# First stage of a fused attention and expert kernel: two products ahead of the means, two small products out of the search, thresholds early, masks of -1 and 0

**Profiler page.** The page is one execution under the profiler, slowest core; times in us unless marked ns, Lnnn a source line. Parts: engine busy times, 40 slices in busy tenths (PEclk is TensorE's granted clock), DMA queues, the critical chain, the costliest instruction groups (busy, mean ns, idle before and its releaser), DMA issues. The chain is left out here.

```text
span 628.7 us, 12275 instructions; the slowest of 8 cores (617.2 to 628.7 us)
## 1 busy us (share of the span) xinstructions
PE 555.5 (88%) x4579; PEld 218.2 (35%) x4579; DVE 490.3 (78%) x835; ACT 402.0 (64%) x779; POOL 164.6 (26%) x224
## 2 busy tenths in 40 slices
PE   1877868899999889999999999999948899899993
PEld 0523541122223222322223232233214456466652
DVE  3488779989899887999899999994137886886555
ACT  1443110079888876999899999997867588342222
POOL 8233007201220120122012220111023676422221
PEclk9999885579999997999999999999989899999998
DMA  8422920223357484454433554420031000000000
GB/s 218 124 81 84 135 45 15 48 40 62 55 90 163 95 180 84 75 98 86 80 65 57 85 89 74 70 44 10 6 109 61 1 2 1 0 2 35 0 1 33
DMA packets 31872, 40.90 MB, mean 65 GB/s; under 512 B 8707, under 2 KB 22405, under 8 KB 31686
## 3 DMA queue, kind: packets, MB, share of 16 engines
q1 hardware_dynamic: 31174, 39.50, 30.9%
q10 hardware_dynamic: 640, 0.64, 0.5%
HBM read 31.05 MB, written 4.59 MB: 57 GB/s over the span
## 5 line engine op out<-in xcount | busy, mean ns | idle before, releaser
L888 DVE TENSOR_REDUCE mx<-s 128x1 f32<-128x1024 f32 x256 | 297.3, 1218 | 22.9 <-PE s L1010 21.1
L866 ACT ACTIVATE pt<-s 128x512 f32<-128x512 f32 x512 | 272.4, 600 | 42.0 <-PE s L1026 39.1
L1010 PE MATMUL s<-ka,qa 64*128 64x512 f16 x512 | 170.8, 411 | 6.6 <-DVE mx L888 3.3
L1026 PE MATMUL s<-qa,ka 64*128 64x512 f16 x512 | 162.7, 389 | 9.4 <-issue 7.7
L1052 PE MATMUL acc<-pt,v 128*32 128x256 f32 x2048 | 165.7, 396 | 0.8
L1026 PEld LDWEIGHTS s<-qa,ka 64*128 64x128 f16 x512 | 36.2, 93 | 116.1 <-ACT pt L866 81.2
L1052 PEld LDWEIGHTS acc<-pt,v 128*32 128x32 f32 x2048 | 41.1, 108 | 102.0 <-ACT pt L866 61.8
L795 POOL TENSOR_TENSOR mb<-mfull,down 128x8 f16<-128x8 f32 x16 | 3.2, 202 | 219.5 <-DVE mfull L892 219.5
L1345 ACT ACTIVATE sg<-gu 128x512 f32<-128x512 f32 x32 | 19.1, 597 | 60.2 <-PE gu L1628 59.0
L1282 POOL TENSOR_TENSOR h_lo<-hh,h_hi 128x512 f16<-128x512 f32 x32 | 37.1, 1160 | 71.4 <-ACT h_hi L1333 71.4
L1501 DVE TENSOR_TENSOR hh<-sg,gu 128x512 f32<-128x512 f32 x32 | 21.9, 686 | 37.3 <-issue 32.8
(11 more groups left out here) (268 smaller groups left out, 607.6 us busy)
## 6 DMA issues: line engine op xcount, KB each, us to landing
qa<-s_q SPq DMA_DIRECT2D x96, 128.0 KB, 3.9
ka<-s_k SPq DMA_DIRECT2D x96, 64.0 KB, 4.1
qa<-em SPq DMA_DIRECT2D x254, 16.0 KB, 1.8
gu_w<-in_xt SPq DMA_DIRECT2D x4, 512.0 KB, 8.9
s_k<-parts SPq DMA_DIRECT2D x8, 256.0 KB, 2.3
gu_w<-in_gate SPq DMA_DIRECT2D x1, 1920.0 KB, 13.2
gu_w<-in_up SPq DMA_DIRECT2D x1, 1920.0 KB, 13.1
down_w<-in_down SPq DMA_DIRECT2D x1, 1920.0 KB, 8.7
```

The costliest lines, as they stand in the source:

```text
L866: nc.scalar.activation(pt[:, tile % PTS], s2[:, entry % RINGS], ACT.Exp, scale=1.0 / SCORE_UNIT).then_inc(s2_free, 1)
L888: nc.vector.reduce_max(mx[:, h % TINY, tq, half:half + 1], s1[:, entry % 2].rearrange("p a k -> p (a k)"), AX_X).then_inc(s1_free, 1)
L1010: mm = nc.tensor.matmul(s1[:, entry % 2, w % 2], qa[0:ROWS, h % 2, kc, tq * P:(tq + 1) * P], ka[0:ROWS, h % 2, kc * CHUNK:(kc + 1) * CHUNK ...
L1026: nc.tensor.matmul(s2[:, entry % RINGS], ka[ROWS:P, h % 2, k * P:(k + 1) * P], qa[ROWS:P, h % 2, k // 4, c * CHUNK:(c + 1) * CHUNK], start ...
```

**Old kernel.**

- time before, 3 runs: 661.63 us median (626.11, 661.63, 667.62)
- profiled execution: time: 630.54 us
- profiled execution: span of the slowest core: 628.7 us
- spans of the eight cores: 617.2 to 628.7 us
- busy, share of the span: TensorE 88%, VectorE 78%, ScalarE 64%, GpSimd 26%
- first stage: 0 to about 94.5 us
- in it, 0 to 20 us: TensorE busy 7.14, VectorE 4.88, DMA share 0.86, granted clock 1.00
- 40 to 60 us (search): TensorE busy 13.91, VectorE 16.52, ScalarE 7.71, granted clock 1.00
- 60 to 80 us (search): TensorE busy 16.16, VectorE 15.51, ScalarE 3.29, granted clock 0.83
- 80 to 100 us (end of the stage, first head): TensorE busy 14.01, VectorE 14.38, ScalarE 2.39, granted clock 0.80

**Reference program.**

```python
# per batch and head (16 heads of 16 features), 64 blocks of 32 tokens
Qh, Kh, Vh = (Qb.mean(2), Kb.mean(2), Vb.mean(2))
low = einsum('bnd,bmd->bnm', Qh, Kh) * SCALE
row_max = low.max(-1, keepdims=True)
norm = low - row_max + band * 5000.0          # band: |i - j| <= 1
top_vals, idx = top_k(norm.reshape(Bm, n * n), 256)     # per head: the 256 chosen pairs of blocks
thresh = top_vals[:, -1]
hi_mask = norm >= thresh
# chosen pairs: exact attention, with the maximum per query; all others: attention on the block means
low_attn = exp(low - row_max - 10000.0 * hi_mask) * BLK
x = layernorm(x + attention(x)); x = layernorm(x + experts(x) + shared(x))
```

**Change tried.** Two of the first four half products stay ahead of the means and two go behind them, so four follow the means. The last chunk of tokens comes in two DMAs, each with its own block sums. The block values are computed right behind the means' products, and the own maxima behind the last product before the search. The fillers therefore begin with a half product; their number falls from 35 to 33, the number of counts. Constants of the threshold are formed inside the search (j = 2, 3, 4), and two dependent steps stand behind the last sum instead of six. The mask in memory holds -1 and 0 instead of -32768 and 0, is made from `ge` and the ties, and is scaled where it is copied out of PSUM and in the halo rows.

```diff
--- before.py
+++ after.py
@@ -129,7 +129,7 @@
         ps_m = ctx.enter_context(nc.psum_tensor("ps_m", [P, 2, CHUNK], F32))
         w_in, wv_in, small_in, search_in = sem("w_in"), sem("wv_in"), sem("small_in"), sem("search_in")
-        xt_in = [sem(f"xt_in{k}") for k in range(KCH)]
+        xt_in = [sem(f"xt_in{k}") for k in range(KCH + 1)]
         xq_in = [sem(f"xq_in{k}") for k in range(QCH)]
         bias_ready, blocks_summed = (sem(n) for n in ("bias_ready", "blocks_summed"))
         means_ready, means_copied, qbd_ready, lows_ready, norm_ready = (
@@ -155,7 +155,7 @@
         EXPONENTS = (127, 64, 32, 16, 8, 4, 2, 1)
         MANTISSA = 23
         COUNTS = 2 + len(EXPONENTS) + MANTISSA
-        EARLY, AFTER_MEANS, BEFORE_SEARCH = 4, 6, 8
+        EARLY, AFTER_MEANS, BEFORE_SEARCH = 2, 6, 8
         TIES = COUNTS
         own_max_at = ps_v[:, 0, 0:QT * HEADS]
         halo_at = ps_v[:, 1, 0:HALVES * HALO]
@@ -164,8 +164,10 @@
         with nc.Block() as block:
             @block.sync
             def _(sp):
-                for k in range(KCH):
+                for k in range(KCH - 1):
                     sp.dma_start(xt[:, k], t["xt"][k]).then_inc(xt_in[k], 16)
+                for a in range(HALVES):
+                    sp.dma_start(xt[:, KCH - 1, a], t["xt"][KCH - 1][:, a]).then_inc(xt_in[KCH - 1 + a], 16)
                 sp.dma_start(search[:], t["search"]).then_inc(search_in, 16)
                 sp.dma_start(wv[:], t["wv"]).then_inc(wv_in, 16)
                 sp.dma_start(bv_all[:], t["bv"].to_broadcast([P, D])).then_inc(wv_in, 16)
@@ -325,10 +327,14 @@
             @block.vector
             def _(dve):
-                for k in range(KCH):
+                for k in range(KCH - 1):
                     dve.wait_ge(xt_in[k], 16)
                     nc.vector.reduce_sum(xsum[:, :, k * KT:(k + 1) * KT],
                                          xt[:, k].rearrange("p a (n t) -> p a n t", t=BLK), AX_X).then_inc(blocks_summed, 1)
+                for a in range(HALVES):
+                    dve.wait_ge(xt_in[KCH - 1 + a], 16)
+                    nc.vector.reduce_sum(xsum[:, a, (KCH - 1) * KT:], xt[:, KCH - 1, a].rearrange("p (n t) -> p n t", t=BLK),
+                                         AX_X).then_inc(blocks_summed, 1)
                 dve.wait_ge(means_copied, 1)
@@ -352,7 +358,7 @@
                     ins.then_inc(sel, 1)
                     dve.wait_ge(sel, steps[0])
-                T, U, SG, POS, V, C, K0, TH, NEED, F, VM, ULP = (st[:, i:i + 1] for i in range(12))
+                T, U, SG, POS, V, C, K0, TH, NEED, F, VM, ULP, NEXT, MORE, STEP, LAST = (st[:, i:i + 1] for i in range(16))
                 CNT, NGE, NEQ = (cnt[:, i:i + 1] for i in range(3))
                 dve.wait_ge(lows_ready, 1)
                 low3 = ps_m[:, 1].rearrange("n (q k) -> n q k", k=NBLK)
@@ -403,37 +409,41 @@
                     if j == 1:
                         step(nc.vector.tensor_scalar(T, T, F, None, ALU.mult))
                         step(nc.vector.tensor_scalar(U, T, SG, None, ALU.mult))
+                    if j == 2:
+                        step(nc.vector.tensor_scalar(ULP, U, 2.0 ** -MANTISSA, None, ALU.mult))
+                        step(nc.vector.tensor_scalar(NEXT, ULP, K0, None, ALU.mult))
+                    if j == 3:
+                        step(nc.vector.tensor_scalar(MORE, K0, -1.0, POS, ALU.add, ALU.mult))
+                        step(nc.vector.tensor_scalar(MORE, MORE, 1.0, None, ALU.add))
+                    if j == 4:
+                        step(nc.vector.tensor_scalar(STEP, ULP, MORE, None, ALU.mult))
                     if j < MANTISSA:
                         step(nc.vector.tensor_scalar(VM, U, -(2.0 ** -(j + 1)), V, ALU.mult, ALU.add))
                         step(nc.vector.tensor_scalar(C, total(), ENOUGH, U, ALU.is_ge, ALU.mult))
                         step(nc.vector.tensor_scalar(V, C, 2.0 ** -j, VM, ALU.mult, ALU.add))
-                step(nc.vector.tensor_scalar(ULP, U, 2.0 ** -MANTISSA, None, ALU.mult))
-                step(nc.vector.tensor_scalar(C, total(), ENOUGH, POS, ALU.is_ge, ALU.subtract))
-                step(nc.vector.scalar_tensor_tensor(T, C, ULP, V, ALU.mult, ALU.add))
-                step(nc.vector.scalar_tensor_tensor(V, K0, T, POS, ALU.mult, ALU.mult))
-                step(nc.vector.scalar_tensor_tensor(T, ULP, K0, T, ALU.mult, ALU.subtract))
-                step(nc.vector.tensor_scalar(F, POS, -1.0, None, ALU.add))
-                step(nc.vector.scalar_tensor_tensor(TH, T, F, V, ALU.mult, ALU.add))
+                step(nc.vector.tensor_scalar(LAST, V, MORE, NEXT, ALU.mult, ALU.subtract))
+                step(nc.vector.tensor_scalar(C, total(), ENOUGH, STEP, ALU.is_ge, ALU.mult))
+                step(nc.vector.tensor_tensor(TH, C, LAST, ALU.add))
                 nc.vector.tensor_scalar(ge[:], norm[:], TH, 0.0, ALU.is_ge, ALU.add, accum_out=NGE)
                 nc.vector.tensor_scalar(work[:], norm[:], TH, 0.0, ALU.is_equal, ALU.add, accum_out=NEQ).then_inc(counted, 1)
                 dve.wait_ge(counted, COUNTS + 1)
-                nc.vector.tensor_tensor_scan(tie_rank[:], work[:], work[:], 0.0, ALU.add, ALU.max)
-                step(nc.vector.tensor_scalar(norm[:], norm[:], TH, -MASK_Q, ALU.is_le, ALU.mult))
+                step(nc.vector.tensor_tensor_scan(tie_rank[:], work[:], work[:], 0.0, ALU.add, ALU.max))
                 dve.wait_ge(totalled, COUNTS + 1)
                 step(nc.vector.tensor_scalar(NEED, totals[:, TIES:TIES + 1], -1.0, float(PAIRS), ALU.mult, ALU.add))
                 step(nc.vector.tensor_tensor(NEED, NEED, totals[:, TIES + 1:TIES + 2], ALU.add))
                 step(nc.vector.tensor_tensor(NEED, NEED, totals[:, TIES + 2:TIES + 3], ALU.subtract))
-                step(nc.vector.scalar_tensor_tensor(work[:], tie_rank[:], NEED, work[:], ALU.is_le, ALU.mult))
-                nc.vector.scalar_tensor_tensor(maskb[:], work[:], MASK_Q, norm[:], ALU.mult, ALU.add).then_inc(masks_ready, 1)
+                step(nc.vector.scalar_tensor_tensor(work[:], tie_rank[:], NEED, work[:], ALU.is_gt, ALU.mult))
+                nc.vector.scalar_tensor_tensor(maskb[:], ge[:], -1.0, work[:], ALU.add, ALU.subtract).then_inc(masks_ready, 1)
                 dve.wait_ge(low_copied, 1)
                 nc.vector.scalar_tensor_tensor(low[:], ge[:], -BIG, low[:], ALU.mult, ALU.add).then_inc(low_masked, 1)
                 dve.wait_ge(mt_ready, 1)
-                nc.vector.tensor_copy(mt[:].rearrange("p n b -> p (n b)"), mask_at_ps).then_inc(mt_done, 1)
+                nc.vector.tensor_scalar(mt[:].rearrange("p n b -> p (n b)"), mask_at_ps, MASK_Q, None, ALU.mult).then_inc(mt_done, 1)
                 dve.wait_ge(mt_done, 1)
                 nc.vector.tensor_copy(em[:, 0].rearrange("p (b t) -> p b t", t=BLK),
                                       mt[:, 0].unsqueeze(2).to_broadcast([P, CB, BLK])).then_inc(expanded, 1)
@@ -449,6 +459,8 @@
                     which, cc, oh = UNITS[n]
                     if a == 0:
                         pe.wait_ge((xt_in if which == "k" else xq_in)[cc], 16)
+                        if which == "k" and cc == KCH - 1:
+                            pe.wait_ge(xt_in[KCH], 16)
                         if n >= 4:
                             pe.wait_ge(x_ready, n - 3)
                     w, x = (wk, xt) if which == "k" else (wq, xq)
@@ -457,10 +469,29 @@
                     if a == HALVES - 1:
                         mm.then_inc(qk_ready, 1)
+                def block_values():
+                    pe.wait_ge(wv_in, 16 * 2)
+                    for i in range(2):
+                        out = ps_m[i * NBLK:(i + 1) * NBLK, 0, 0:D]
+                        for a in range(HALVES):
+                            last = nc.tensor.matmul(out, xsum[:, a], wv[:, a], start=(a == 0), stop=(a == HALVES - 1))
+                    last.then_inc(vlow_ready, 1)
+                def own_maxima():
+                    pe.wait_ge(rm_widened, 1)
+                    for tq in range(QT):
+                        wide = rm_wide[:, tq % 2 * (NBLK // SEG // 2):(tq % 2 + 1) * (NBLK // SEG // 2)].rearrange("p q t -> p (q t)")
+                        c, s2 = divmod(tq // 2, 2)
+                        picked = small[:, C_SEL + c * HROWS:C_SEL + (c + 1) * HROWS].rearrange("p (n s) -> p n s", s=2)[:, :, s2]
+                        last = nc.tensor.matmul(own_max_at[:, tq * HEADS:(tq + 1) * HEADS], wide, picked, start=True, stop=True)
+                    last.then_inc(rmx_ready, 1)
                 pe.wait_ge(w_in, 16 * 3)
                 for m in range(EARLY):
                     product(m)
-                pe.wait_ge(blocks_summed, KCH)
+                pe.wait_ge(blocks_summed, KCH + 1)
                 for w, weights in enumerate((wq, wk)):
                     for oh in range(HALVES):
                         g = w * HALVES + oh
@@ -472,6 +503,8 @@
                     product(m)
+                pe.wait_ge(means_copied, 1)
```

(61 more changed lines are left out.)

**Estimate beforehand.** Only the first stage, about 94 of 629 us, changes, bounded by a VectorE–TensorE chain and its two ends. 0.3 - 0.4 + 1.0 + 2.2 = 3.1 us off the earlier median gives 658.5 us, range 620 to 666.

**Outcome.** About level: a run takes 0.44% less time than it did.

The changed kernel took 625.46 us (median of 12 runs, 624.06 to 653.66), the kernel before 628.13 us (median of 12, 626.11 to 667.62). The ratio is 0.9956 with a 95% interval of 0.9944 to 0.9968: 2.8 us less, within 2.0 and 3.5 us. Executions in which the cores of one die ran at a lower granted clock are left out of the ratios and, in the experiments, of the times; the three times of before that were known at first, with a median of 661.63 us, held two of them.

What follows compares the result with a forecast made beforehand.

Steps and rivals of the forecast that it cites:

- the start: First stage, up to the low scores: earlier means, with TensorE instead of the awaited operand setting the low scores, gain 0.3 us.
- the search: Threshold search in the first stage: the added constants lengthen two rounds by about 0.2 us each, a loss of 0.4.
- the end of the stage: Last sum to mask products: 1.0 us from dependent steps removed and 2.2 from the wait and the pass.
- the four steps taken off VectorE's chain: Behind the search's last sum: four of six dependent steps go, each about 0.25 us with its gap, gain 1.0 us.
- a pass over the scores that goes: End of the first stage: one pass over the scores is removed, gain 0.46 us.
- the wait of the mask products on TensorE: Behind the search: two value tiles move inside it, so mask products start when the mask is there, gain 1.75 us.
- The block means: Start of the first stage: two half products less ahead of the means bring these about 2 us forward.
- four half products behind the means: Between means and low scores: two more half products now stand there, costing 1.94 us.
- The strongest way to the other side: Earlier, denser products change the clock or delay first sums; attention gives back more than won: 665 us; slower by over 2%: 0.03.

**Why the forecast was wrong in its time and nearly right in its difference.**

**The time.** The forecast of 658.5 us was the median of three first times, 661.63 us, less 3.1. The step that failed is that base: twelve runs of the same kernel have a median of 628.13 us, and the changed kernel took 625.46. Ten of the twelve lie between 626.11 and 629.5 us; the two that do not, 661.63 and 667.62, were both among the first three. The third of these, 626.11, and the profiled execution's own 630.54 lay within 0.7% of each other, and the forecast should have stood on them. Read as a difference, 3.1 us was forecast and 2.8 us (2.0 to 3.5) measured. That the two are so near is in part luck: counted from the first product, the first stage gave 2.1 us, as the start was missed by 1.1 us and the end by 0.4 to the one side and the search by 0.4 to the other.

**The main cause of the outcome: the path from the last sum of the threshold search to the first product that brings the mask into the layout of the attention (the mask products) got 2.8 us shorter, from 8.17 to 5.36 us in the mean of the cores. The rest of the change cost 0.7 us in sum,** so that the attention starts 2.1 us earlier behind the first product. The forecast had 3.2 us for the end of the stage: 1.0 for the four steps taken off VectorE's chain, which measured 1.01; and 2.2 for a pass over the scores that goes and for the wait of the mask products on TensorE. The pass gave 0.38 and not 0.46, as one step now waits for the scan, and the wait 1.42 and not 1.75.

**Why the two tiles cost what they cost.** Two value tiles, eight matmuls, stood behind the last sum, as there were 35 pieces of TensorE work to put between 33 counts. The forecast said that with 33 pieces they would go out of the end. That is so, but it took their 3.55 us as given. They were that long because TensorE had idled 2.08 us ahead of them, and the granted clock fell to 0.50 at the end of that time or up to 1.2 us behind it. With only the threshold's arithmetic shortened, and both tiles still behind the search, the idle time was 1.07 us, the clock stayed at 1.00, the tiles took 1.97 us on all cores, and the path from the last sum to the mask products took 5.75 us: 2.42 of the 2.81 us came from that part alone, of which only 1.01 is arithmetic. Its whole time fell by as much as that of the full change, to a ratio of 0.9952 (0.9933 to 0.9971) against 0.9956. With only the two small products (own maxima and block values) moved out of the search the path took 6.75 us, a gain of 1.42, which is the other way to the same 1.4 us: the tiles were gone, but the long idle time stayed, and the products behind it ran slowly and gave 0.58 back. So the parts do not add up; 2.42 and 1.42 make 3.84, and both together gave 2.8. The shorter mask alone moved nothing (8.16 us), as TensorE came last. It counts once TensorE no longer does: thresholds and masks without the move took 5.75 us, and with the move 5.36, a gain of 0.39.

Counted over the profiled executions of all eight kernels, the clock fell at the end of the idle time of 2.08 us or shortly behind it on 29 of 32 cores, and at that of 1.07 us on 2 of 32: with four products ahead of the means again in the changed kernel it fell on cores 3 and 5, 0.4 us behind the short idle time, and the halo products there took 3.4 us and not 1.92. So the shorter idle time makes the fall rare and does not exclude it. The Trainium skill, "TensorE: Matmul & The Clock Gate", part 1 on the clock gate, says that the throttled state is the default and that activity releases it; by that rule idle time lowers the clock, and these traces agree on most cores, with 0.50 behind 2.08 us of idle time and 1.00 behind 1.07.

**The start: 0.3 us of gain forecast, 0.76 us lost.** The block means did come some 2 us earlier, as forecast (3.7 us behind the first product and not 5.9), but the low scores followed their start by 7.9 us in the mean and not by 4.9. The forecast let four half products behind the means take twice the 1.94 us of two. That holds on four cores (3.65 us); on the other four they took 4.68 to 6.14 us, and where they did the weight loads followed each other at 0.86 us for a part of the time and not at 0.43. The granted clock column reads 1.00 in that stretch, but the trace holds no record of the clock there: its records begin, at full clock, at 14.9 to 15.8 us on the four cores that were in time and at 20.7 to 24.6 us on the four late ones. On core 5 the first is at 24.55 us, between the last pass at the doubled spacing (23.07) and the first at the single one (24.67). So the late cores ran at the lower level until then, and the 1.00 of the kernel before for its first 20 us is no measurement either, as its records begin at 15.5 to 18.9 us. Why the clock rose late on four cores only stays open. With four products ahead of the means again it was 4.90 to 4.92 us from means to low scores on all cores, and the first count came as before; that the early part causes the late cores is shown by this. Taken alone in the kernel before, the early part (two half products ahead of the means and not four, the last chunk of tokens in two loads) gave 0.58 us at the start and lost 0.56 in the search, where TensorE ran slowly again, at a granted clock of 0.63 on core 0: ratio 0.9997.

**The search: a loss of 0.4 us forecast, none measured, by two errors that cancel.** The three rounds with new constants took 1.86, 1.86 and 1.67 us instead of 1.60 each, a loss of 0.57 us. Not forecast was the gain of the first rounds. The second took 1.35 and not 1.59 us, as the moved products no longer stand ahead of its sum. The fourth took 1.79 and not up to 2.04 us, and there it is the clock: in the kernel before, seven cores had a granted clock of 0.50 around it (core 0 from 30.7 to 34.1 us), and the eighth, at 1.00, took 1.79 us too; with the two small products moved the clock of no core fell in the search before 55 us. With the move alone the search was 0.62 us shorter.

**The strongest way to the other side** was that the clock and late transfers would give back more than was won. The clock did cost at the start, but from there to the end of the kernel the attention and what follows took 529.0 us after and 529.1 before. The kernels with one or two parts of the change took 526.7 to 528.2 for it, so this shows no large loss and cannot exclude a small one; the 2.8 us (2.0 to 3.5) of the whole time beside the 2.1 to 2.7 of the first stage leave little room for it.

**What to carry to other kernels.**

Work behind an idle time of TensorE can take longer than the same work elsewhere in the trace (here 3.55 us and not 1.97): ask whether the wait ahead of it can be shortened. A microsecond of small steps on VectorE was worth 2.4 us at the end of the stage here, less the 0.9 us that they cost where they were put instead. Parts that remove the same wait by different ways do not add; run each alone. When three times of one kernel lie 6% apart, a small difference must not be subtracted from their median: take as the base the times that agree with the profiled execution's own.

**What had not been expected of the hardware.**

With thresholds alone the search was 0.9 us longer, not 0.57: one late round took 1.98 us on every core. Core 0, timeline, of that kernel:

```profile
72.22 0.18 PE L574 MATMUL ps_m<-cnt,adders 128*128 128x1 f16 x1 [0.45 <-DVE maskb L372]
...
72.88 0.22 DVE L417 TENSOR_SCALAR st<-ps_m,st 128x1 f32<-128x1 f32 x1 [0.60 <-PE ps_m L574]
...
74.20 0.18 PE L574 MATMUL ps_m<-cnt,adders 128*128 128x1 f16 x1 [0.83 <-DVE maskb L372]
```

The sum was there at 72.40 and VectorE took it up 0.48 us later, where 0.11 is usual (it idled 0.60 us, in the rounds around it 0.22). The same round was long in all three kernels with the early thresholds and four early products (1.95 to 1.99 us), in the changed kernel it was not (1.60), and the seventh round took 1.84 instead of 1.79 us there. It follows the program and not the core or the data; its cause was not looked for. Around an idle time of 2.08 us TensorE's clock fell on seven of eight cores in three kernels and on all eight in a fourth, and behind one of 1.07 us on two of eight in one kernel of four, which shows that one look at one core is not enough for such a stretch.
